# Gates and ups of a routed mixture with the weights as the stationary operand

### What does this kernel compute?

```python
hg = jnp.einsum('eih,th->eti', Wg, x_flat)
hu = jnp.einsum('eih,th->eti', Wu, x_flat)
y = jnp.einsum('ehi,eti->eth', Wd, jax.nn.silu(hg) * hu)
return jnp.einsum('eth,te->th', y, cw)
```

### What does the change do?

In `gate_up` the operands change places: a 128-column slice of the weights is stationary and the block's turned rows (128 columns) move, so that the product has the inner width on partitions. The turn of the hidden rows on TensorE, its bank and its waits go; silu, product and split run on the turned form, and a new semaphore `hid_low` says that the split is done.

```diff
@@ ring_events
-        if k:
-            turn.append(f"H{k - 1}")
@@ ScalarE
             def silu(k):
                 act.wait_ge(act_filled.sem, act_filled.at(f"G{k}"))
                 if k >= 2:
-                    act.wait_ge(turn_used.sem, turn_used.at(f"H{k - 2}"))
+                    act.wait_ge(hid_low.sem, hid_low.at(k - 2))
...
             def hidden_high(k):
-                act.wait_ge(turn_filled.sem, turn_filled.at(f"H{k}"))
+                act.wait_ge(dve_used.sem, dve_used.at(f"U{k}"))
...
-                act.activation(hM[k % 2][:, 0, :], turn_b(f"H{k}")[:], ACT.Copy).then_inc(hid_high.sem, 1)
+                act.activation(hM[k % 2][:, 0, :], sgM[k % 2], ACT.Copy).then_inc(hid_high.sem, 1)
@@ VectorE
             def hidden_low(k):
                 dve.wait_ge(hid_high.sem, hid_high.at(k))
-                dve.tensor_tensor(hM[k % 2][:, 1, :], turn_b(f"H{k}")[:], hM[k % 2][:, 0, :], ALU.subtract).then_inc(turn_used.sem, 1)
+                dve.tensor_tensor(hM[k % 2][:, 1, :], sgM[k % 2], hM[k % 2][:, 0, :], ALU.subtract).then_inc(hid_low.sem, 1)
@@ TensorE
             def gate_up(bank, name, k, off, reg):
                 room(bank, name)
                 if off == 0:
                     pe.wait_ge(turn_used.sem, turn_used.at(f"X{k}"))
                 x = xgT[k % 2]
-                for c in range(DC):
-                    high_w, low_w = (we[s][:, off + c * INTER:][:, bass.ds(reg, INTER)] for s in range(2))
-                    pe.matmul(bank(name)[:], x[:, 0, c, :], high_w, start=(c == 0), stop=False)
-                    pe.matmul(bank(name)[:], x[:, 1, c, :], high_w, start=False, stop=False)
-                    ins = pe.matmul(bank(name)[:], x[:, 0, c, :], low_w, start=False, stop=(c == DC - 1))
+                for o in range(IC):
+                    for c in range(DC):
+                        high_w, low_w = (we[s][:, off + c * INTER + o * P:][:, bass.ds(reg, P)] for s in range(2))
+                        out = bank(name)[:, o * P:(o + 1) * P]
+                        pe.matmul(out, high_w, x[:, 0, c, :], start=(c == 0), stop=False)
+                        pe.matmul(out, high_w, x[:, 1, c, :], start=False, stop=False)
+                        ins = pe.matmul(out, low_w, x[:, 0, c, :], start=False, stop=(c == DC - 1))
                 ins.then_inc(bank.filled.sem, 1)
-
-            def turn_hidden(k):
-                name = f"H{k}"
-                room(turn_b, name)
-                pe.wait_ge(dve_used.sem, dve_used.at(f"U{k}"))
-                for i in range(IC):
-                    ins = pe.transpose(turn_b(name)[:, i * P:(i + 1) * P], sgM[k % 2][:, i * P:(i + 1) * P], ident)
-                ins.then_inc(turn_filled.sem, 1)
 
             def down(k, reg):
                 name = f"Y{k}"
                 room(act_b, name)
-                pe.wait_ge(turn_used.sem, turn_used.at(f"H{k}"))
+                pe.wait_ge(hid_low.sem, hid_low.at(k))
...
             for k in range(BLOCKS + 1):
-                if k:
-                    turn_hidden(k - 1)
                 if k < BLOCKS:
                     gate_up(act_b, f"G{k}", k, 0, regs[k])
                     gate_up(dve_b, f"U{k}", k, E0, regs[k])
```

More of the change, by code:

```diff
@@ L431, in kernel_body @@
         hid_high = signal("hid_high", range(BLOCKS))
+        hid_low = signal("hid_low", range(BLOCKS))
         y_stored = [sem(f"y_stored{i}") for i in range(2)]
@@ L1805, in turn_block @@
                 ins.then_inc(turn_filled.sem, 1)
-            def expert(s, off, n, reg):
-                return we[s][:, off:off + E_COLS - 2 * E0 - INTER if n == INTER else off + E_COLS - 2 * E0 - DIM][:, bass.ds(reg, n)]
             def gate_up(bank, name, k, off, reg):
@@ L1908, in back_down @@
                     ins.then_inc(mix_filled.sem, 1)
-            pe.wait_ge(turn_used.sem, turn_used.at(f"H{BLOCKS - 1}"))
+            pe.wait_ge(turn_used.sem, turn_used.at(f"X{BLOCKS - 1}"))
             pe.wait_ge(act_used.sem, act_used.at(f"Y{BLOCKS - 1}"))
```

### Where does the old version spend its time?

The page is one execution under the profiler, slowest core; times in us unless marked ns, Lnnn a source line. Parts: engine busy times, 40 slices in busy tenths (PEclk is TensorE's granted clock), DMA queues, the critical chain, the costliest instruction groups (busy, mean ns, idle before and its releaser), DMA issues.

```text
span 508.4 us, 8968 instructions
## 1 busy us (share of the span) xinstructions
PE 376.7 (74%) x3180; PEld 262.2 (52%) x3180; DVE 331.6 (65%) x776; ACT 206.6 (41%) x476; POOL 251.0 (49%) x230
## 2 busy tenths in 40 slices
PE   1249889999894969310798999999101499798997
PEld 1237667767684656210365666666001267474755
DVE  5989678778676763598632333433179898979541
ACT  5015445444552436310132333333032477866552
POOL 5858696477857192273928212200472755422300
PEclk9989999999998898755698999999755599899999
DMA  7578672654728000142152222110210100000000
GB/s 245 186 238 255 227 215 84 208 176 165 241 85 260 10 23 1 62 129 88 32 195 85 63 63 63 52 46 32 72 44 28 32 11 1 21 1 23 0 23 21
DMA packets 39386, 48.38 MB, mean 95 GB/s; under 512 B 3024, under 2 KB 31568, under 8 KB 39216
## 3 DMA queue, kind: packets, MB, share of 16 engines
q1 hardware_dynamic: 37472, 42.70, 26.4%
q0 software_dynamic: 1872, 5.11, 3.8%
HBM read 34.31 MB, written 13.50 MB: 94 GB/s over the span
## 4 chain that ended last, share of the span: by engine, by line
PE 51%; DVE 26%; DMA 8%; issue 5%; POOL 4%; ACT 4%; SPq 1%; ACTq 0%; DVEq 0%; POOLq 0%
PE act_b L1552 6%; PE dve_b L1906 5%; DVE nmx L1088 4%; PE dve_b L1552 3%; PE turn_b L1552 3%; PE act_b L1607 3%; DVE work L1070 3%; PE act_b L1609 2%; DMA stack_rows<-misc 2%; DMA region<-stack_rows 2%; PE dve_b L1581 2%; PE act_b L1838 2%; PE act_b L1840 2%; PE act_b L1839 2%; PE act_b L1626 2%
## 5 line engine op out<-in xcount | busy, mean ns | idle before, releaser
L1088 DVE TENSOR_REDUCE nmx<-dve_b 128x2 bf16<-128x512 f32 (+1 forms) x96 | 59.8, 678 | 4.1 <-PE dve_b L1582 3.9
L788 ACT ACTIVATE probs<-act_b 128x512 f32<-128x512 f32 x96 | 50.7, 602 | 10.5 <-PE act_b L1611 10.4
L587 POOL TENSOR_TENSOR we<-stage,we 128x1024 f16<-128x1024 f32 x24 | 52.9, 2205 | 2.0
L676 POOL DMA_INDIRECT vcols<-token_rows,index x23 | 23.2, 1010 | 55.3 <-PE turn_b L1804 38.9
L1581 PE MATMUL dve_b<-region 128*128 128x128 f16 (+1 forms) x256 | 37.2, 254 | 15.3 <-DMA region<-stack_rows 11.2
L1357 DVE TENSOR_TENSOR probs<-turn_b,probs 128x512 f16<-128x512 f32 x23 | 15.9, 692 | 38.0 <-ACT probs L894 38.0
L730 POOL TENSOR_TENSOR we<-we 128x512 f32<-128x512 f32 (+1 forms) x18 | 19.3, 1080 | 43.3 <-ACT we L970 43.3
L1609 PE MATMUL act_b<-nmR,pick 128*128 128x256 bf16 (+1 forms) x256 | 38.2, 253 | 0.0
L1607 PE MATMUL act_b<-region 128*128 128x256 f16 (+1 forms) x128 | 37.7, 335 | 0.4 <-ACT probs L788 0.4
L1552 PE MATMUL act_b<-region,we 128*128 128x512 f16 (+1 forms) x180 | 36.0, 348 | 1.7 <-ACT we L970 1.0
L1353 DVE SCALAR_TENSOR_TENSOR probs<-dve_b,probs 128x512 f32<-128x512 f32 x23 | 15.9, 691 | 29.7 <-PE dve_b L1819 29.7
(11 more groups left out here) (261 smaller groups left out, 1038.5 us busy)
## 6 DMA issues: line engine op xcount, KB each, us to landing
stage<-in_weights SPq DMA_DIRECT2D x24, 512.0 KB, 4.9
stack_rows<-misc SPq DMA_DIRECT2D x8, 512.0 KB, 3.1
stack_rows<-misc SPq DMA_DIRECT2D x16, 256.0 KB, 3.4
region<-stack_rows SPq DMA_DIRECT2D x16, 256.0 KB, 3.1
region<-stack_rows SPq DMA_DIRECT2D x32, 128.0 KB, 3.6
stage<-in_weights SPq DMA_DIRECT2D x8, 384.0 KB, 3.9
expert_rows<-probs SPq DMA_DIRECT2D x23, 128.0 KB, 2.3
region<-in_weights SPq DMA_DIRECT2D x1, 1152.0 KB, 5.5
```

The costliest lines, as they stand in the source:

```text
L587: pool.tensor_tensor(low, s, high, ALU.subtract).then_inc(w_ready, 1)
L788: act.activation(probs[:, k % 6, :], act_b(name)[:], ACT.Exp, scale=SCORE_DOWN).then_inc(act_used.sem, 1)
L1088: dve.tensor_reduce(nmx[h][:, t, h0:h0 + nh], dve_b(name)[:].rearrange("p (h n) -> p h n", h=nh), X, ALU.max, negate=True).then_inc(dve_us ...
```

### What were the times without the change?

| what | before |
|---|---|
| median of 3 runs | 510.18 us |
| the profiled execution | 510.19 us |
| its span | 508.4 us |
| TensorE products busy | 376.7 us (74%), x3180 |
| TensorE weight loads busy | 262.2 us (52%), x3180 |
| VectorE, ScalarE, GpSimd busy | 331.6, 206.6, 251.0 us |
| mean granted TensorE clock | 0.893 |

### What did the forecast say?

The prediction took TensorE to set the mixture's pace: removing the 0.44 us turn, less 0.16 us for shorter products, saves about 0.28 us a block, 5 us over 18 blocks of 510.2 us, giving 505 us, range 501 to 525.

### Faster or slower?

The edit cost 5.0% of the run time.

The changed kernel took 536.07 us (median of 4 runs, 534.65 to 538.39) against 510.1 us of the kernel before on the same chip: a ratio of 1.050 (95% interval 1.045 to 1.056). It is slower by 26 us.

The account below looks back on a forecast made before the run.

Parts of the forecast that it names:

- TensorE sets the pace in the mixture: First mixture, once the gathers have run ahead: TensorE sets the pace, one block following the other every 4.56 us.
- a block of 4.56 us: First mixture before the change: distance between blocks, marked by the hidden rows' turn; twelve products fill about 2.6 us.
- 48 products of 128 columns cost hardly more than 12 of 512: Gates and ups of a block: 48 products take 2.76 us, 0.16 us more than now, weight loads hidden.
- 0.0575 us was forecast: Pace of one 128-column product, taken from the attention scores, where four start within 0.23 us.
- a forecast of 4.28 us: Block of the mixture after the change: saves about 0.28 us of 4.56 us.
- the turn of the hidden rows and its 0.44 us: TensorE in each block of the mixture: the change removes this turn, 0.44 us of the 4.56 us.
- the forecast 5 us: Whole-kernel saving: about 18 blocks after 270 us at 0.28 us each, of 510.2 us.
- The step that failed: Issue of slice addresses: 0.1 us each, 8 places a block now, 20 after, 2 us, hidden if issue runs ahead.
- The slower case: Issue can't run ahead: 16 groups each pay 0.1 us beside 0.17 us, block 1.3 us more, kernel about 533 us.
- the slower side: Whole kernel: slower by over 1%, chance 0.30, against 0.46 faster by over 1% and 0.24 within 1%.

### Why was the prediction wrong?

The cause of the 26 us is the register instructions on TensorE's issue side, where the trace lists register instructions, waits for semaphores and loads of registers. Cutting gates and ups into slices of 128 columns raised the slices whose address is worked out from 4 to 16 a block, and the register instructions for them from 8 to 32. With 4 of them a block and everything else of the change kept (all groups of a gate or up reading one slice), the kernel took 505.18 us and a block 4.21 us; with the weights at fixed addresses (of expert k mod 8 and not the block's own) and 32 register instructions put between the products, it took 547.34 us and a block 6.40 us; with the fixed addresses alone, 505.72 us and 4.21 us. The change as made took 536.07 us and 6.03 us. Whether added instructions of another kind would cost as much was not tried; the 36 more products and weight loads of a block do not, as at fixed addresses they followed at 0.056 us.

Point by point:

- That TensorE sets the pace in the mixture, and that a block of 4.56 us is the unit to count in, was right. The mixture grew by 24.1 us: 22.0 us in the last 15 distances between turns of gathered rows, at 6.03 - 4.56 = 1.47 us each, and 2.4 us behind the last turn. The first seven distances took 36.3 us before and 36.0 us after. There the kernel before lost time that the changed one did not: TensorE stood 2.3 us for VectorE and 2.1 us for a gather, and behind each wait the granted clock was 0.50 (1.2 GHz) for 3.4 us. The changed kernel, at its slower pace, stood 0.2 us for VectorE and not at all for that gather, and its granted clock was 1.00 from 251 to 390 us.
- That 48 products of 128 columns cost hardly more than 12 of 512, weight loads hidden, was right. At fixed addresses they followed at 0.056 us where 0.0575 us was forecast, and a block took 4.21 us against a forecast of 4.28 us.
- That the turn of the hidden rows and its 0.44 us would be saved was right. The gain without the register instructions was larger than the forecast 5 us: with fixed addresses the mixture took 111.6 us in place of 119.0, 7.4 us less. That the medians of 504.11 to 505.72 us stand so near the forecast 505 us is in part luck, as the kernel before took 512.55 to 512.88 us beside them and not 510.2 us.
- The step that failed: working out a slice's address was put at 0.1 us, 20 of them at 2 us a block, "which hides if issue runs ahead". That term was mis-sized, and it did not hide. The 0.1 us came from starts after a wait, 0.24 us for the first down and 0.14 us for a turn. In the trace of that first down, in the kernel before, the fused instruction starts at 357.39 us, the first weight load at 357.49 us, and the single instruction of the same slice only at 357.52 us, behind that load: the estimate held one of the two register instructions of a slice, and nothing of the three products that have to be issued with them. Where issue is the slower side, a group of three products and its address takes 0.24 us, so 20 of them are 4.7 us a block. The load of the block's offset register with its check (records of 0.30 + 0.15 + 0.02 us) holds issue for another 0.65 us, and three waits for semaphores for 0.35 us. That is 5.7 us, over the 4.21 us of the products. The 0.3 us left up to 6.03 us are longer steps between some groups; what makes them stays open.
- The slower case was named: 0.1 us beside 0.17 us for each of 16 groups, 1.3 us a block, 533 us. Its place, addresses ahead of products too short to hide them, was the right one. That its result came close to the 1.47 us and 536.07 us is in part luck, as its form was another. The 0.24 us is the pace of issue, in place of the 0.17 us of the products, and the first three or four groups of a block, issued while the downs ran, still followed at 0.17 us. So of the 6.03 - 4.21 = 1.82 us the groups of a block lost only about 1.05 us; some 0.75 us is the gap ahead of the turn of gathered rows, in which the offset register is loaded and which that case did not have.
- The range ended at 525 us and gave the slower side 0.30, though nothing in the trace had shown issue running ahead of products this short with an address each. The products of the attention scores, from which their pace was taken, have no register instruction between them. In the mixture before the change, eight slices a block at 0.24 us, the offset load and four waits come to about 3 us of issue, under 4.56 us; so the issue side left no mark in the chain of waits.

### What carries over to other kernels?

In this kernel a slice picked by a register brought two register instructions with it, and their price is per slice, not per column: count them, and hold their sum per round against the time of the products that should hide them. Cutting a product into shorter ones with an address each multiplies the first and leaves the second nearly as it was (2.6 us a block for 12 products, 2.7 us for 48). An experiment that adds work has to be looked up in its own trace before it is believed: with four additions to a spare register ahead of each group, the kernel took 504.11 us and seemed to refute the cause, but the additions, whose result nothing used, left no record in the trace, and the program had as many instructions as without them.

### What did the runs show of the hardware that was not expected?

- A register instruction costs issue over twice its record. The records are 46 and 32 ns, 0.078 us a group; a group of three products with them takes 0.24 us, and with the ups alone at fixed addresses, 16 of them fewer, a block fell from 6.03 to 4.44 us, about 0.1 us for each; with the 0.3 us of longer steps left out it is still 0.08 us. What fills the rest was not seen in any view and stays open.
- A longer record goes into the pace one for one. With records of 32 and 32 ns a group took 0.225 us, with 46 and 32 ns 0.237 us, with 56 and 32 ns 0.247 us.
- The Trainium skill, in "Advanced Engine Details and Errata", section "Sequencer Loop", says that other engine instructions can be read and queued while a control instruction executes. If that is taken of register instructions, and products went on being queued beside them, a group would have stayed at the 0.17 us of its products; the run with fixed addresses and 32 register instructions a block shows 0.25 us, so here the measurement doesn't agree.
- An address in a register costs the load or product nothing that can be measured: 48 such loads a block in 4.21 us, as with fixed addresses. Where issue sets the pace, a group less its two records is 0.16 us with register addresses (0.237 - 0.078) and with fixed ones (0.247 - 0.088).
- 128-column products with a weight load each, 48 in a row, keep 0.056 us, 2.7 us in all. The Trainium skill, in "TensorE: Matmul & The Clock Gate", section "Back-to-back issue gap", gives about 81 ns a product for a sustained stream of load and product at 128 columns. By that page's figure an estimate for the 48 is 3.9 us; the measured 2.7 us decides.
